# Attention output of a two-layer decoder: numerators and denominators repacked by DMA and multiplied on GpSimd, in place of twelve TensorE transposes per group

### What is the reference?

```python
q, k, v = (x @ W[n] for n in "qkv")              # 128 columns = 16 heads of 8
logits = einsum('bhqd,bhkd->bhqk', q, k) * scale # + distance penalty, or a causal mask, or nothing
attn = softmax(logits, axis=-1)
out = einsum('bhqk,bhkd->bhqd', attn, v)         # the sum over keys, divided by the softmax's denominator
out = out.transpose(0, 2, 1, 3).reshape(B, T, 128)
x = x + out @ W_out + b_out
```

### What does the change do?

The twelve transposes per group, the two reciprocals and two multiplications on VectorE, and ScalarE's copy of the result are gone. The value tile puts each head's eight values on even columns and ones on the odd ones, so that every numerator row has its denominator on a row of its own. After each pair's copy (`copy_o`), SyncE issues four DMAs (`out_rows`): two gather 64 numerator rows each into `raw`, in the order that the output weights want, and two gather 32 denominator rows each into `dens`. VectorE inverts the 128x256 denominators once per group (`invert`), SyncE spreads them to `den` with four more DMAs (`den_rows`), and GpSimd multiplies (`weighted`) into `oT`. The output projection moves from step 10 to step 14 and the residual from 11 to 15.

```diff
+            def out_rows(g, pair):
+                sync.wait_ge(o_copied, 2 * g + pair + 1)
+                wait(sync, o_normed, g - 1)
+                wait(sync, r_ready, g)
+                for b in range(2):
+                    sync.dma_start(dens[HALF * pair + 32 * (1 - b):HALF * pair + 32 * (2 - b), :], osb[1::4, pair, b, :]).then_inc(o_dma[pair], 16)
+                for b in range(2):
+                    sync.dma_start(raw[HALF * (1 - b):HALF * (2 - b), g % 2, 2 * P * pair:2 * P * (pair + 1)],
+                                   osb[0::2, pair, b, :]).then_inc(o_dma[pair], 16)
+            def den_rows(g):
+                sync.wait_ge(r_ready, g + 1)
+                wait(sync, o_normed, g)
+                for pair in range(2):
+                    for k in range(2):
+                        sync.dma_start(den[k::2, 2 * P * pair:2 * P * (pair + 1)], rdens[HALF * pair:HALF * (pair + 1), :]).then_inc(den_dma, 16)
-            for i in range(-AHEAD, NGALL):
+            for i in range(-AHEAD, NGALL + 1):
...
                     stack(qst, qp, Q_PART, p2, True, qh_ready)
+                if group_on(i - 1):
+                    out_rows(i - 1, 1)
                 if group_on(i):
                     max_rows(i, 1)
                 if group_on(p2):
                     stack(qst, qp, Q_PART, p2, False, q_split)
                     stack(kst, kp, K_PART, p2, True, kh_ready)
+                if group_on(i - 1):
+                    den_rows(i - 1)
+                if group_on(p2):
                     stack(kst, kp, K_PART, p2, False, k_split)
+                if group_on(i):
+                    out_rows(i, 0)
                 if group_on(i + 1):
                     max_rows(i + 1, 0)
...
+            def weighted(g):
+                for k in range(2):
+                    pool.wait_ge(o_dma[k], 64 * (g + 1))
+                pool.wait_ge(den_dma, 64 * (g + 1))
+                wait(pool, oproj_done, g)
+                nc.gpsimd.tensor_tensor(oT[:, :], raw[:, g % 2, :], den[:, :], ALU.mult).then_inc(o_normed, 1)
...
-            def normalise(g, pair):
-                u = 2 * g + pair
-                dve.wait_ge(otr_done, u + 1)
-                wait(dve, ontr_done, g)
-                heads = ps_e[:, :].rearrange("q (h e) -> q h e", e=16)
-                dve.reciprocal(rden[:, :], heads[:, :, HD:HD + 1].rearrange("q h e -> q (h e)")).then_inc(den_ready, 1)
-                dve.wait_ge(den_ready, u + 1)
-                dve.tensor_tensor(on[:, 2 * pair:2 * pair + 2, :].rearrange("q s (h e) -> q (s h) e", e=HD), heads[:, :, 0:HD],
-                                  rden[:, :].unsqueeze(2).to_broadcast([P, 2 * H, HD]), ALU.mult).then_inc(o_normed, 1)
+            def invert(g):
+                for k in range(2):
+                    dve.wait_ge(o_dma[k], 64 * (g + 1))
+                wait(dve, den_dma, g, unit=64)
+                dve.reciprocal(rdens[:, :], dens[:, :]).then_inc(r_ready, 1)
...
             def copy_o(u):
                 act.wait_ge(pv_done, 2 * (u + 1) * NB)
-                wait(act, otr_done, u - 1)
-                nc.scalar.activation(osb[:, u % 2, :], ps_o[:, :, :, :].rearrange("p s b q -> p (s b q)"), ACT.Identity).then_inc(o_copied, 1)
+                wait(act, o_dma[u % 2], u // 2, unit=64)
+                nc.scalar.activation(osb[:, u % 2, :, :].rearrange("p b n -> p (b n)"), ps_o[:, :, :, :].rearrange("p b s q -> p (b s q)"), ACT.Identity).then_inc(o_copied, 1)
...
-                        if at == 7 and group_on(i - 1):
-                            act.wait_ge(ontr_done, i)
-                            wait(act, oproj_done, i - 1)
-                            nc.scalar.activation(oT[:, :], ps_e[:, 0:GT], ACT.Identity).then_inc(oT_ready, 1)
...
-            def transpose_out(g, pair):
-                u = 2 * g + pair
-                pe.wait_ge(o_copied, u + 1)
...
-                for k in range(2):
-                    for b in range(2):
-                        to = 2 * P * k + P * (1 - b)
-                        op = pe.transpose(ps_e[:, to:to + P], osb[:, pair, (2 * k + b) * P:(2 * k + b + 1) * P], const["ident"][:, :])
-                op.then_inc(otr_done, 1)
...
-                        if at == 7 and group_on(i - 1):
-                            pe.wait_ge(o_normed, 2 * i)
-                            for j in range(GS):
-                                op = pe.transpose(ps_e[:, j * P:(j + 1) * P], on[:, j, :], const["ident"][:, :])
-                            op.then_inc(ontr_done, 1)
...
-                        if at == 10 and group_on(i - 1):
-                            pe.wait_ge(oT_ready, i)
...
+                        if at == 14 and group_on(i - 1):
+                            pe.wait_ge(o_normed, i)
+                            wait(pe, x_done, i - 1)
...
                             wo = parts[a]["w"]["wo"]
                             if parts[a].get("h_out"):
                                 op = pe.matmul(ps_e[:, 0:GT], wo[:, :], oT[:, :], start=True, stop=True)
```

More of the change, by code:

```diff
@@ L155, in attention_stage @@
         pt = sb("pt", [P, NB, HB * P])
-        osb = sb("osb", [P, 2, 512])
-        rden = sb("rden", [P, 2 * H])
-        on = sb("on", [P, GS, P])
+        osb = sb("osb", [P, 2, 2, 2 * P])
+        raw, den = sb("raw", [P, 2, GT]), sb("den", [P, GT])
+        dens, rdens = sb("dens", [P, 2 * P]), sb("rdens", [P, 2 * P])
         oT = sb("oT", [P, GT])
@@ L176, in attention_stage @@
         t_ready, t_fallen, p_ready, pv_done = sem("t_ready"), sem("t_fallen"), sem("p_ready"), sem("pv_done")
-        o_copied, otr_done, den_ready, o_normed = sem("o_copied"), sem("otr_done"), sem("den_ready"), sem("o_normed")
-        ontr_done, oT_ready, oproj_done, x_done = sem("ontr_done"), sem("oT_ready"), sem("oproj_done"), sem("x_done")
+        o_copied, o_normed, oproj_done, x_done = sem("o_copied"), sem("o_normed"), sem("oproj_done"), sem("x_done")
+        o_dma = [sem(f"o_dma{k}") for k in range(2)]
+        r_ready, den_dma = sem("r_ready"), sem("den_dma")
         bo_step, bo_ready = sem("bo_step"), sem("bo_ready")
@@ L290, in _ @@
                     msplit(i + 1, 0)
+                if group_on(i - 1):
+                    weighted(i - 1)
                 if own_kv(p0):
@@ L401, in values @@
                 wait(dve, pv_done, (g - RING3 + 1) * GS * NB)
-                dve.tensor_copy(v1[:, g % RING3, :, 0:P].rearrange("t b (j e) -> t b j e", e=32)[:, :, :, 0:HD],
+                dve.tensor_copy(v1[:, g % RING3, :, 0:P].rearrange("t b (j e) -> t b j e", e=32)[:, :, :, 0:2 * HD:2],
                                 ps_x[:, 0:GT].rearrange("t (b j e) -> t b j e", j=HB, e=HD)).then_inc(v_ready, 1)
@@ L440, in _ @@
                             mcopy(i, 1)
-                        if at == 4 and group_on(i - 1):
-                            normalise(i - 1, 1)
                         if at == 5 and group_on(p2):
                             values(p2)
+                        if at == 7 and group_on(i - 1):
+                            invert(i - 1)
                         if at == 10 and group_on(i + 1):
                             mcopy(i + 1, 0)
-                        if at == 11 and group_on(i - 1) and not part_of(i - 1).get("h_out"):
-                            residual(i - 1)
-                        if later and i == late + 1 and at == 12:
+                        if later and i == late + 1 and at == 9:
                             for k in range(1, len(parts)):
@@ L453, in _ @@
                             statistics(p0)
-                        if at == 14 and group_on(i):
-                            normalise(i, 0)
+                        if at == 15 and group_on(i - 1) and not part_of(i - 1).get("h_out"):
+                            residual(i - 1)
         @block.scalar
@@ L524, in _ @@
                             nc.scalar.activation(xnT[:, :], ps_x[:, 0:GT], ACT.Identity).then_inc(xT_ready, 1)
[L525 to L530, removed]
                         if at == 13 and group_on(p1):
@@ L538, in _ @@
                             q_evicted(p1, qf[:, :], qf_ready)
+                        if at == 15 and group_on(i - 1) and part_of(i - 1).get("h_out"):
+                            act.wait_ge(oproj_done, i)
+                            act.wait_ge(fold_read, 2)
+                            g1 = (i - 1) % NG
+                            nc.scalar.activation(hT[:, g1 * GT:(g1 + 1) * GT], ps_e[:, 0:GT], ACT.Identity,
+                                                 bias=part_of(i - 1)["w"]["bo_col"][:, :]).then_inc(x_done, 1)
         @block.tensor
@@ L610, in weigh @@
                 for j in range(HB):
-                    op = pe.matmul(ps_o[32 * j:32 * (j + 1), n % 2, c // 2, :], flat[:, first + 32 * j:first + 32 * (j + 1)],
+                    op = pe.matmul(ps_o[32 * j:32 * (j + 1), c // 2, n % 2, :], flat[:, first + 32 * j:first + 32 * (j + 1)],
```

(27 more changed lines are left out.)

### What does the profiler show before the change?

How to read it: one execution, slowest core, us unless ns; L and a number is a source line. 1 busy time by engine, 2 the same in 40 slices (tenths; PEclk the granted TensorE clock), 3 DMA queues, 4 the chain that set the end, 5 groups by cost and what they waited for, 6 DMA issues and landing times. The chain is left out here.

```text
span 1252.1 us, 37849 instructions
## 1 busy us (share of the span) xinstructions
PE 1015.6 (81%) x12687; PEld 671.1 (54%) x12687; DVE 796.1 (64%) x2098; ACT 710.4 (57%) x1501; POOL 619.8 (50%) x724
## 2 busy tenths in 40 slices
PE   2799999999999999999444992899993532299996
PEld 1345554555455455565434991456651322299996
DVE  5578888886665567774562661688756645166664
ACT  3256655566676667776114982387771110299896
POOL 5444333443442335340275884555503277488786
PEclk9689999999999999999556996599997655599999
DMA  4322221222232233330732523333301363144453
GB/s 116 98 72 64 81 54 53 66 74 72 66 92 79 75 100 99 99 93 4 175 108 36 67 37 95 105 88 92 105 5 44 117 187 90 50 62 65 59 65 39
DMA packets 145118, 98.49 MB, mean 79 GB/s; under 512 B 22530, under 2 KB 141522, under 8 KB 144960
## 3 DMA queue, kind: packets, MB, share of 16 engines
q1 hardware_dynamic: 119984, 83.20, 24.7%
q0 software_dynamic: 19920, 11.36, 6.7%
q10 hardware_dynamic: 5056, 1.85, 0.6%
HBM read 27.71 MB, written 19.98 MB: 38 GB/s over the span
## 5 line engine op out<-in xcount | busy, mean ns | idle before, releaser
L349 DVE TENSOR_REDUCE attn_mx<-attn_ps_s 128x4 f32<-128x512 f32 x512 | 344.2, 685 | 131.5 <-PE attn_ps_s L552 130.5
L467 ACT ACTIVATE attn_pt<-attn_ps_t 128x512 f32<-128x512 f32 x512 | 302.6, 597 | 158.6 <-PE attn_ps_t L595 115.4
L552 PE MATMUL attn_ps_s<-kst,qst 62*128 62x128 bf16 x2048 | 209.0, 225 | 8.9 <-DMA kst<-attn_kp 3.8
L611 PE MATMUL attn_ps_o<-attn_pt,v 128*32 128x128 f32 x4096 | 205.5, 285 | 0.2
L595 PE MATMUL attn_ps_t<-qst,kst 64*128 64x128 bf16 x2048 | 203.5, 220 | 0.9 <-ACT attn_pt L467 0.9
L552 PEld LDWEIGHTS attn_ps_s<-kst,qst 62*128 62x128 bf16 x2048 | 118.7, 97 | 141.8 <-issue 96.7
L1152 ACT ACTIVATE ffn_hid<-ffn_ps_h,ffn_W 128x128 f32<-128x128 f32 x468 | 135.1, 367 | 47.0 <-PE ffn_ps_h L1096 36.7
L1033 POOL DMA_INDIRECT out<-ffn_yb,ffn_xb x78 | 122.6, 1572 | 43.1 <-issue 41.9
L1096 PE MATMUL ffn_ps_h<-ffn_xT,ffn_w 128*128 128x128 f32 x936 | 127.4, 280 | 0.5 <-DVE ffn_w L1331 0.4
L273 POOL TENSOR_SCALAR attn_mneg<-attn_mx 128x32 f32<-128x32 f32 x64 | 18.9, 296 | 216.4 <-DVE attn_mx L349 216.4
L1104 PE MATMUL ffn_ps_y<-ffn_w,ffn_hid 128*128 128x128 f32 x936 | 125.1, 277 | 0.9 <-ACT ffn_w L1155 0.9
(11 more groups left out here) (203 smaller groups left out, 1749.3 us busy)
## 6 DMA issues: line engine op xcount, KB each, us to landing
qst<-attn_qp SPq DMA_DIRECT2D x192, 128.0 KB, 2.5
kst<-attn_kp SPq DMA_DIRECT2D x192, 128.0 KB, 2.5
ffn_xb<-rows SPq DMA_DIRECT2D x117, 65.0 KB
ffn_W<-in_F_w SPq DMA_DIRECT2D x2, 2048.0 KB, 9.8
ffn_W<-in_F_w SPq DMA_DIRECT2D x16, 256.0 KB, 5.2
X<-in_x SPq DMA_DIRECT2D x8, 256.0 KB, 6.4
qst<-attn_mpT SPq DMA_DIRECT2D x128, 8.0 KB
attn_xn<-in_ctx SPq DMA_DIRECT2D x8, 256.0 KB, 2.7
```

The costliest lines, as they stand in the source:

```text
L349: dve.tensor_reduce(mx[:, m // 2 % 2, at:at + HB], ps_s[:, c % 2, :].rearrange("q (h k) -> q h k", h=HB), AX.X, ALU.max).then_inc(s_max, 1)
L467: nc.scalar.activation(pt[:, c, :], ps_t[:, c % 2, :], ACT.Exp).then_inc(p_ready, 1)
L552: op = pe.matmul(ps_s[:, c % 2, j * P:(j + 1) * P], qst[rows, slot, h, s * P:(s + 1) * P], kst[rows, slot, h, s * P:(s + 1) * P], start=ex ...
L611: op = pe.matmul(ps_o[32 * j:32 * (j + 1), n % 2, c // 2, :], flat[:, first + 32 * j:first + 32 * (j + 1)], pt[:, c, j * P:(j + 1) * P], s ...
```

### How fast was the old version?

| | |
|---|---|
| median of 3 runs | 1251.17 us (1246.18 to 1251.21) |
| profiled execution, own time / span | 1253.92 us / 1252.1 us |
| busy share of the span: TensorE, VectorE, ScalarE, GpSimd | 81%, 64%, 57%, 50% |
| TensorE busy in 130 to 170 us (alibi), 370 to 410 us (causal), 490 to 530 us (cross) | 39.67, 40.00, 39.58 of 40 us |
| VectorE busy in the same stretches | 34.30, 23.20, 29.96 of 40 us |
| granted clock in the same stretches | 1.00, 1.00, 1.00 |
| one group, by the repeat of SyncE's issues: alibi, causal, cross | 25.35, 23.15, 18.1 us |
| DMA of stacked queries or keys, issue to landing (median) | 2.5 us |
| one tensor_tensor of 128x512 f32 in SBUF on GpSimd | 1.16 us |

### What was expected?

The prediction took SyncE's in-order issue queue to bound cross and plain attention, with TensorE busy nearly without a gap before. Terms +43, -10, -8 and +16 us sum to +41 us, trimmed a little to 1286 us, range 1225 to 1318.

### Did it help?

The edit cost 7.4% of the run time.

The changed kernel takes 1342.21 us (median of 4 runs, 1334.39 to 1348.25) against 1251.19 us: 1.0737 times as long, 95% interval 1.0679 to 1.0795 (ratios here are estimated from the runs and lie up to 0.3 per cent from the quotient of the medians). The profiled execution has a span of 1345.2 us against 1252.1 us, 93.1 us more.

What follows compares the result with a forecast made beforehand.

Steps and rivals of the forecast that it cites:

- the sum that was forecast: Whole kernel: cross and plain +43 us, causal -10, penalty -8, pipeline drains +16, together +41 us.
- The queue as the new bound: Cross and plain attention: twelve more SyncE issues per group make a chain of about 21 us against 18.1 us.
- Its size: Cross and plain attention: about 2.7 us lost in each of 16 groups, +43 us.
- In the causal groups the chain just fits: Causal groups of 23.15 us: SyncE's lengthened chain still fits, so about 1.2 us is gained per group, -10 us.
- The groups with the penalty: Distance-penalty attention: VectorE, close behind TensorE, leaves a gain of about 1 us per group, -8 us.
- The value of the transposes: TensorE, all attentions: twelve fewer transposes per group at about 0.16 us each take away about 2.0 us of work.
- if the queue fitted: Faster case: issues take 0.4 us, 1.4 us gained per group in 32 groups, about 1222 us; chance of faster 0.26.
- The ends of the pipelines: Drains of the two pipelines pass through two more DMA steps, 8 us each, +16 us.
- The reciprocal: VectorE, each group: one 256-column reciprocal, about 1.8 us in one piece, holds up the maxima that TensorE waits for.
- The clock: Rival tested in the experiments: TensorE's lower granted clock is the cause and not a result; no chance given.

### Why was the prediction right in direction and too small in size?

The kernel took 1342.21 us, above the forecast of 1286 us and the end of its range, 1318 us. The direction and the main mechanism were right. Of 52 us between the sum that was forecast and the trace, 20 come from the causal groups, where the sign was wrong; 12 come from cross and plain groups, 10 from those with the penalty and 10 from the ends of the pipelines.

**The cause.** The kernel became 91 us slower because SyncE's one queue of DMA issues, and no longer TensorE, sets the pace of cross and plain attention: the twelve new issues per group stand ahead of the row maxima that the next turned scores wait for. TensorE waited 17.7 us for row maxima in the cross stretch, where it had waited for nothing before. With these issues left out, and the rest of the change in place (the product then reads constants), the kernel took 1220.87 us, less than the 1249.58 us before the change. With nothing but these issues added to the old kernel it took 1299.96 us. With the row maxima merely moved ahead of the copied results in the queue it took 1291.80 us instead of 1342.21 us. All transfers were still made there, at 123 GB/s against 111 in the cross stretch, and TensorE waited for row maxima 0.2 us instead of 17.7: they were late by their place among the issues, not by crowding among the transfers.

**The queue as the new bound: right.** The forecast was that about 0.64 us per issue, strictly in order, would turn into a loop of about 21 us between the copies of the same pair in two successive groups, against about 18 us per cross or plain group. The group became 22.3 us long.

**Its size: too small.** The forecast was 2.7 us per cross or plain group, 43 us in all (21 less 18.1 would have been 2.9 us). The trace gives 4.0 and 4.5 us per group, about 55 us up to the ends of the two pipelines. Between a pair's copy and the last row maxima that the next iteration needs stand 25 issues, as was reckoned; eight of the new ones, not six as was said, stand between the two issues of row maxima. In one cross group, 23.1 us long, the 25 issues took 17.35 us where about 16 were reckoned, because some stretched (two transfers of the numerators took 2.27 us instead of 1.23, three of the keys 2.46 instead of 1.89), and 1.3 us of waits and gaps came on top. The landing and the way to the next copy took 4.5 us where 5 were reckoned.

**"In the causal groups the chain just fits": wrong, and the largest part of the miss.** A gain of 1.2 us per group was forecast, 10 us in all; each lost 1.3 us, 10 us in all. What was left out is that the queue stands still while the next issue in it waits. There, in 8 groups, SyncE waited 20.3 us for ScalarE's copies before it could issue the copied results, and 13.8 us for VectorE's reciprocal before it could issue the inverted denominators, and all that was behind them, row maxima included, waited too; TensorE waited 13.0 us for row maxima. The groups had room for a gain: without the twelve issues they took 21.5 us, and with the row maxima ahead of the copied results 22.2 us, against 23.2 us before. With the issues alone in the old kernel, where none waited for a reciprocal, TensorE waited for no row maxima there and the groups took 23.5 us. How much of the causal loss is each wait and how much the issues ahead was not measured apart.

**The groups with the penalty: wrong too.** A gain of 1 us each was forecast and there was a loss of 0.2 us. Little was to be had: without the issues such a group fell only from 25.6 to 25.0 us, with VectorE busy 172.6 of 199.9 us.

**The value of the transposes: too high for most groups.** The 2.0 us per group that the transposes took on TensorE were priced at a gain of 1.0 us (penalty), 1.2 us (causal) and 1.4 us (cross and plain, if the queue fitted). With the issues left out the groups gained 0.6 us (penalty), 1.7 us (causal) and 0.8 us (cross, plain). In cross and plain attention of the changed kernel they are worth nearly nothing: twelve transposes put back left these groups at 22.5 and 22.2 us, against 22.3 us. Groups with the penalty got 1.0 us longer by them.

**The ends of the pipelines: mis-sized.** 8 us each were forecast; the first got 11 us longer and the second 15. The path of the last pair alone, from its copy to the residual, went from 5.9 to 14.1 us, 8.2 us more and as forecast; the rest comes ahead of it, after the last row maxima are turned.

**The reciprocal: right in its time, and not the cause as the kernel stands.** 1.8 us were reckoned for 256 columns from the times of 8 and 32; it takes 1.74 us. The wait for VectorE's maxima in cross attention is 5.2 us with the issues and 5.2 us without. With the row maxima moved ahead it is 12.3 us: the reciprocal then waits for the copied results, and VectorE's next maxima wait behind it. The Trainium skill, in "VectorE: DVE Perf Modes" (First, the fixed hardware budget), says that the reciprocal runs as a divide step with a repeat count of eight; the trace agrees in kind, with 1744 ns for 256 columns against 682 ns for a maximum over 512.

**The clock: a result, as far as tried.** TensorE's granted clock was 0.90 in the cross stretch; it fell only after TensorE had begun to wait, and was 1.00 once the issues were left out. With the transposes put back it rose to 0.95 and the group got no shorter.

The sum shows how the misses added up: 43 - 10 - 8 + 16 = 41 us forecast, 55 + 10 + 2 + 26 = 93 us by the traces.

The Trainium skill, in "DMA: Bandwidth & Descriptors" (Issuing engines are not separate DMA queues), says that spreading DMAs over several issuing engines saves only the time to start them, which it calls usually small beside the DMA itself. Here an issue took 0.6 us and a transfer landed after 2.0 us, and 28 such issues per group in one queue set the pace; the measurement decides. The Trainium skill, in "DMA: Bandwidth & Descriptors" (Anatomy of one DMA — SWDGE (gpsimd) path), says that a semaphore wait happens on the issuing sequencer, before dispatch; the trace of SyncE's queue agrees, with 58.6 us in all in which SyncE waited for the reciprocal ahead of its next issue.

### What carries over to other kernels?

Count the issues of a DMA queue as you count an engine's busy time: here 12 DMAs of 32 or 64 KB cost 0.6 us each, and a queue with room to spare came to set the pace. In an in-order queue put what the bottleneck waits for ahead of what can be late, and put no issue in front of it that waits for another engine. A saving on the busiest engine is worth only what the next limit leaves: here, with the new issues left out, 0.6 to 1.7 us of 2.0 us per group.

### What did the runs show that was not expected?

An issue's time hardly follows the size: per issue 0.59 us for 32 KB, 0.62 us for 64 KB, 0.63 us for 128 KB of stacked queries, and 0.68 to 0.72 us for 8 KB of row maxima; a load of 256 KB from DRAM took 0.40 us. Single issues stretch, the pair of numerator transfers from 1.23 to 2.27 us; what stretches them was not tried. And work put back on TensorE raised its granted clock (0.90 to 0.95 in cross attention) while the group took the same 22 us. Once the row maxima went first, the next wait showed: the reciprocal, which needs the copied results, held up VectorE's maxima.
